# One Trainium2 core, a 16 x 256 token hybrid block: the last three groups' first channel block convolved behind the input projection instead of folded into it

## The chip, the cores and the metric

The kernel runs on one core of one Trainium2 chip. The metric is the time of one execution in microseconds on the device, median of several. The core has a matrix engine (PE, with its weight loads), three elementwise engines (DVE, ACT, POOL) and a queue of DMA issues (SP). Each engine works its own instructions in order, and they wait for each other by semaphores.

## The reference, cut to what matters

Input is x of 16 sequences of 256 tokens with 128 channels, float32. Four layers follow each other with residuals: causal attention, a routed layer of 8 experts, a Mamba mixer with a dense layer behind it, and the experts once more. The change lies in the mixer:

```python
xz = x @ w_in                              # 128 -> 2 * 256 channels
xm, z = jnp.split(xz, 2, axis=-1)
xc = conv(xm, w_conv)                      # per channel, 4 taps over time, 3 zeros ahead of a sequence
xm = silu(xc + b_conv)
proj = xm @ w_xproj                        # dt (64), B (16), C (16)
delta = softplus(dt @ w_dt + b_dt)
h = exp(delta * A) * h + delta * B * xm    # scan over time, N = 16 states
y = (h * C).sum(-1) + xm * Dp
out = (y * silu(z)) @ w_out
```

## The kernel before

Tokens are handled in 8 groups (NG) of 512 (G), two sequences each; channels lie on the 128 partitions, so the 256 inner channels are two blocks (NB), b = 0 and b = 1. Stages: attention; router and experts; then the mixer's input stage, one group after another (`in_proj(g)` on PE); the delta stage, again by group (`to_raw`, `project`, `turned_bc` on PE, `folded` and `softened` on ACT, `projected` and `soft` on DVE); 128 scan steps (group by state, L1289) with the products around them; the output stages. Each engine's order of work is written out by hand in its own block of the program, and that order, with the semaphores, is all that schedules it.

Input stage, group g. DVE joins the experts' rows and makes the norm factors (`joined`, `factors`). ACT scales four 128 x 128 tiles of rows (`mixer_rows`, L722), PE turns them (`turned_group`, L1568) into bank 0, ACT copies them into xaT with scale and bias (`turned_group`, L713). xaT has three zero columns ahead of each sequence. Then:

- Block b = 0 is convolved on PE. `wfold` holds the block's input weights times each of the four taps, and four products over xaT shifted by 0 to 3 columns (L1589) add up in bank 2. ACT takes silu of it straight into xm[:, 0] (L735).
- Block b = 1 is one product (L1597) into bank 3 or 1 (`X1_BANK`, by parity of g). ACT copies it, scaled by the last tap, into `conv_sum` (L739), DVE adds the three earlier taps from the bank (`later_taps`, L1209), and ACT takes silu of the sum one group later (`second_block`, L709).
- z is two products (L1601) into banks 4 and 5, and two silus of ACT (L742) into zs.

PE's order in a group is: four folded products, the turn of the next group, x1, z. `project(0)` (L1580) stands inside group 7. Behind the loop come `to_raw(0)` (L1618, banks 4 and 5, 64 rows of input), a wait for all convolutions, and `project(1)`. ACT's `folded(0)` (L754 to L756) is followed by `second_block(7)`, a table load (L797) and `softened(0)` (L763, L764). DVE does `later_taps(4)` to `later_taps(6)` behind the last factors, then `projected(0)` (L1238), `later_taps(7)`, `projected(1)`.

m_conv counts finished sets of taps, m_x1 and m_xc the silus of the blocks 1 and 0 (m_xc begins at 1), m_taps the scaled copies.

Of the kernel before, what the change touches and what calls it, by code (L numbers as in the profile page):

```python
# [5 lines left out]
P = 128  # L6
# [41 lines left out]
def hybrid_kernel(nc, x_in, qk, ov, ln1_g, ln1_b, w_in, w_conv, b_conv, w_xproj, w_dt, b_dt, A_log, Dp, w_out,  # L48
# [27 lines left out]
    with ExitStack() as ctx:  # L76
# [172 lines left out]
        wconv_s = sb("wconv_s", [P, TAPS])  # L249
# [170 lines left out]
        X1_BANK = (3, 1)  # L420
        SUM_LAG = 3
# [13 lines left out]
        def _(sp):  # L435
# [19 lines left out]
            with nc.allow_non_contiguous_dma(reason="small weights"):  # L455
                sp.wait_ge(s_wide, 1)
                sp.dma_start(Wg_s[:, 0:E], Wg).then_inc(s_router, 16)
                for v, w in ((g1, ln1_g), (b1, ln1_b), (g2, ln2_g), (b2, ln2_b)):
                    ld(v[:, :], w.rearrange("(p a) -> p a", a=1))
                ld(win_s[:, :], w_in)  # L460
                ld(wconv_row[0:1, :, :], w_conv.rearrange("(a c) k -> a k c", a=1))
                ld(wconv_s[:, :], w_conv[P:2 * P, :])
                ld(bconv_s[:, :], b_conv.rearrange("(b p) -> p b", p=P))
                ld(wx_s[:, :, :], w_xproj.rearrange("(b p) r -> p b r", p=P))
                ld(wdt_s[:, :], w_dt)
                ld(bdt_s[:, :], b_dt.rearrange("(b p) -> p b", p=P))
                ld(Aneg[:, :, :], A_log.rearrange("(b p) n -> p b n", p=P))
                ld(Dp_s[:, :], Dp.rearrange("(b p) -> p b", p=P))
                ld(wout_s[:, :, :], w_out.rearrange("(b p) d -> p b d", p=P))
                ld(bff1_s[:, :], b_ff1.rearrange("(c p) -> p c", p=P))  # L470
                ld(bff2_s, b_ff2.rearrange("(a d) -> a d", a=1).broadcast_to([3, D]))
# [152 lines left out]
        def _(act):  # L624
# [82 lines left out]
            def second_block(g):  # L707
                act.wait_ge(m_conv, g + 1)
                A(xm[:, 1, g * G:(g + 1) * G], conv_sum[:, g % 2], ACT.Silu, bias=bconv_s[:, 1:2]).then_inc(m_x1, 1)  # L709

# [19 lines left out]
            for g in range(NG):  # L730
                at = slice(g * G, (g + 1) * G)
                if g + 1 < NG:
                    turned_group(g + 1)
                act.wait_ge(m_xc_ps, g + 1)
                A(xm[:, 0, at], bank[2], ACT.Silu, bias=bconv_s[:, 0:1]).then_inc(m_xc, 1)  # L735
# [3 lines left out]
                A(conv_sum[:, g % 2], bank[X1_BANK[g % 2]], ACT.Copy, scale=wconv_s[:, PAD:TAPS]).then_inc(m_taps, 1)  # L739
# [153 lines left out]
        def _(dve):  # L893
# [308 lines left out]
            def later_taps(g):  # L1202

                acc = conv_sum[:, g % 2].rearrange("p (q t) -> p q t", q=GB)
                x1 = bank[X1_BANK[g % 2]].rearrange("p (q t) -> p q t", q=GB)
                dve.wait_ge(m_taps, g + 1)
                for k in range(PAD - 1, -1, -1):
                    late = PAD - k
                    last = V.scalar_tensor_tensor(out=acc[:, :, late:S], in0=x1[:, :, 0:S - late],  # L1209
                                                  scalar=wconv_s[:, k:k + 1], in1=acc[:, :, late:S], op0=ALU.mult,  # L1210
# [3 lines left out]
                last.then_inc(m_conv, 1)  # L1214
# [166 lines left out]
        def _(pe_):  # L1381
# [192 lines left out]
            def project(g):  # L1574

                pe_.wait_ge(m_x1, g + 1)
                if g > 1:
# [6 lines left out]
            def in_proj(g):  # L1584
                seqs = slice(g * GB, (g + 1) * GB)
                pe_.wait_ge(m_turn.xT, g + 1)
                pe_.wait_ge(m_xc, g + 1)
                for k in range(TAPS):
                    last = mm(bank[2], wfold[:, k, 0:P], xaT[:, seqs, k:k + S], start=(k == 0), stop=(k == TAPS - 1))  # L1589
                last.then_inc(m_xc_ps, 1)  # L1590
                if g + 1 < NG:
# [3 lines left out]
                if g == NG - 1:  # L1595
                    project(0)
                mm(bank[X1_BANK[g % 2]], win_s[:, P:2 * P], xaT[:, seqs, PAD:SP_], start=True,  # L1597
                   stop=True).then_inc(m_x1_ps, 1)
                pe_.wait_ge(m_z, g + 1)
# [107 lines left out]
            pe_.wait_ge(m_xc, NG + 1)  # L1707
            pe_.wait_ge(m_conv, NG)
            for g in range(NG):
                if g + 1 < NG:  # L1710
                    project(g + 1)
                if g > 0:
# [122 lines left out]
```

## Time and profile before

| | us |
|---|---|
| median of 3 runs | 910.09 (909.96 to 910.84) |
| the profiled execution's own time | 910.72 |
| its span, first to last instruction | 908.7 |
| PE busy in the span | 666.0 |
| DVE busy | 683.0 |
| ACT busy | 555.3 |
| POOL busy | 457.8 |

The span is what the trace covers; the execution's own time lies 2.0 us above it. All times in rows are microseconds from the span's start. A timeline merges neighbouring instructions of one line into one row, with the start, the time from the first's start to the last's end, the engine, line, operation, what is written and read, the count, and in brackets the engine's idle time ahead of the row and who ended it.
### The profile page before, as it was taken

What the parts mean: (1) busy time and instruction counts of PE and PEld (TensorE: products, weight loads), DVE (VectorE), ACT (ScalarE), POOL (GpSimd) and SP (SyncE); (2) the same over time, 40 slices, a digit from 0 to 9 for tenths busy, and PEclk for the clock granted to TensorE, in tenths of its full rate; (3) what the DMA queues carried; (4) which work ended last, traced back from release to release, by engine and by line L of the source; (5) the groups of instructions that cost most, each with busy time, mean ns of one, the idle gap of its engine ahead of it and who ended that gap; (6) DMA issues with size and microseconds to landing.
All of it is one profiled execution on the core that took longest, in us unless ns stands there. A gap on an engine that the chain in (4) does not pass through costs nothing.

```text
span 908.7 us, 14486 instructions
## 1 busy us (share of the span) xinstructions
PE 666.0 (73%) x4541; PEld 538.5 (59%) x4542; DVE 683.0 (75%) x1727; ACT 555.3 (61%) x1180; POOL 457.8 (50%) x314
## 2 busy tenths in 40 slices
PE   3997016964999788989898999989899960169600
PEld 2886006862443378878787888878677750068500
DVE  7885882547946699999999999999987668835322
ACT  1565311333768999999999999999455544113200
POOL 4000006737400099899999989898410000067374
PEclk9999556996999899999999999999999985569955
DMA  8000301432100223333333333233400003024333
GB/s 227 13 1 1 93 0 47 110 75 53 35 2 6 40 81 105 101 110 96 109 99 104 106 104 106 95 112 120 128 1 1 1 1 93 0 49 111 73 99 81
DMA packets 61926, 63.37 MB, mean 70 GB/s; under 512 B 9095, under 2 KB 42698, under 8 KB 61866
## 3 DMA queue, kind: packets, MB, share of 16 engines
q1 hardware_dynamic: 57322, 53.30, 19.8%
q0 software_dynamic: 4544, 9.32, 4.7%
q8 instruction: 32, 0.52, 0.2%
q14 instruction: 28, 0.23, 0.1%
HBM read 50.92 MB, written 11.67 MB: 69 GB/s over the span
## 4 chain that ended last, share of the span: by engine, by line
ACT 35%; PE 26%; DVE 16%; POOL 12%; issue 7%; DMA 3%; DVEq 0%; POOLq 0%; SPq 0%; ACTq 0%
ACT work L809 16%; ACT dBuT L792 8%; ACT wfold L792 8%; POOL work L585 7%; POOL r_zs L590 5%; DVE work L1022 4%; PE bank L1756 3%; PE bank L1589 2%; PE bank L1580 2%; PE decay_ps L1618 1%; DMA work<-normed_rows,source 1%; PE decay_ps L1601 1%; PE bank L1744 1%; PE decay_ps L1744 1%; PE decay_ps L1702 1%
## 5 line engine op out<-in xcount | busy, mean ns | idle before, releaser
L1289 DVE TENSOR_TENSOR_SCAN work<-work,decay_ps 128x1024 f32<-128x1024 f32 x128 | 291.2, 2276 | 7.0 <-issue 3.2
L611 POOL TENSOR_TENSOR work<-work,C_bc 128x1024 f32<-128x1024 f32 x86 | 204.0, 2375 | 14.6 <-DVE work L1289 10.8
L585 POOL DMA_INDIRECT work<-normed_rows,source x78 | 74.9, 961 | 270.0 <-DVE source L1123 246.7
L809 ACT ACTIVATE work<-r_delta,Aneg 128x510 f32<-128x510 f32 x256 | 170.8, 721 | 1.6 <-DVE work L1272 1.0
L1672 PE MATMUL bank<-ident,work 128*128 128x128 f32 x1024 | 132.7, 273 | 0.0
L1672 PEld LDWEIGHTS bank<-ident,work 128*128 128x128 f32 x1024 | 115.9, 142 | 0.2 <-POOL work L611 0.2
L611 POOL TENSOR_TENSOR work<-work,win_s 128x1024 f32<-128x1024 f32 x42 | 99.7, 2375 | 7.1 <-DVE work L1289 5.1
L695 ACT ACTIVATE work<-bank 128x256 f32<-128x256 f32 x78 | 30.0, 384 | 91.5 <-PE bank L1528 88.5
L792 ACT ACTIVATE dBuT<-duT,B_T 128x256 f32<-128x256 f32 x192 | 83.6, 508 | 0.0
L792 ACT ACTIVATE wfold<-duT,B_T 128x256 f32<-128x256 f32 x192 | 83.5, 507 | 0.1
L590 POOL DMA_INDIRECT r_zs<-routed_out,pos x64 | 60.7, 949 | 41.6 <-DMA routed_out<-work 22.7
L1654 PE MATMUL decay_ps<-ident,wfold 128*128 128x128 f32 x384 | 55.5, 281 | 24.1 <-ACT wfold L792 19.8
L1654 PEld LDWEIGHTS decay_ps<-ident,wfold 128*128 128x128 f32 x384 | 42.0, 142 | 35.7 <-ACT wfold L792 34.9
L1654 PE MATMUL decay_ps<-ident,dBuT 128*128 128x128 f32 x384 | 55.2, 280 | 6.2 <-ACT dBuT L792 3.2
L1654 PEld LDWEIGHTS decay_ps<-ident,dBuT 128*128 128x128 f32 x384 | 42.0, 142 | 16.5 <-ACT dBuT L792 16.0
L1163 DVE SCALAR_TENSOR_TENSOR X<-r_zs,gate,X 128x128 f32<-128x128 f32 x64 | 18.3, 346 | 42.1 <-DMA r_zs<-routed_out,pos 41.7
L1539 PE MATMUL decay_ps<-r_du,work 128*128 x312 | 43.9, 293 | 5.6 <-ACT work L695 4.7
L1489 PE MATMUL bank<-n_reached,same_expert 128*128 128x3 bf16 x30 | 5.6, 187 | 54.8 <-DVE work L1022 54.8
L1539 PEld LDWEIGHTS decay_ps<-r_du,work 128*128 128x128 f32 x312 | 39.4, 201 | 10.3 <-issue 10.2
L1528 PE MATMUL bank<-work 128*128 128x128 f32 x312 | 42.9, 290 | 2.6 <-DVE work L1143 2.6
L689 ACT ACTIVATE r_zs<-r_zs,rows_p 128x1248 bf16<-128x1248 bf16 x2 | 2.7, 1336 | 67.4 <-DVE r_zs L1112 67.4
L1141 DVE COPY work<-r_du 128x256 f32 x78 | 20.5, 310 | 28.8 <-PE bank L1528 25.9
(280 smaller groups left out, 1417.3 us busy)
## 6 DMA issues: line engine op xcount, KB each, us to landing
C_bc<-routed_out SPq DMA_DIRECT2D x86, 256.0 KB, 3.1
win_s<-routed_out SPq DMA_DIRECT2D x42, 256.0 KB, 3.2
routed_out<-work SPq DMA_DIRECT2D x26, 192.0 KB
normed_rows<-r_zs SPq DMA_DIRECT2D x2, 2048.0 KB, 9.0
X<-in_L_attn_a_input_data SPq DMA_DIRECT2D x4, 512.0 KB, 5.9
r_du<-in_L_ffn_W SPq DMA_DIRECT2D x2, 1024.0 KB, 7.3
r_du<-in_L_ffn_W SPq DMA_DIRECT2D x4, 512.0 KB, 9.1
out<-X SPq DMA_DIRECT2D x8, 256.0 KB, 2.3
```

The lines of the kernel that those rows point to most:

```text
L585: pool.indirect_dma_start(out=xin[:, i % 2, s, :], out_offset=None, in_=normed_rows, in_offset=bass.IndirectOffsetOnAxis(ap=source[:, k:k ...
L590: pool.indirect_dma_start(out=Y[:, j, :], out_offset=None, in_=routed_out, in_offset=bass.IndirectOffsetOnAxis(ap=pos[:, j:j + 1], axis=0) ...
L611: pool.tensor_tensor(h[:, m % 4], h[:, m % 4], col(C_bc[m % 3]).broadcast_to([P, NB, G]), ALU.mult).then_inc(c_hC, 1)
L695: A(rhT[:, s], bank[s][:, 0:F], ACT.Gelu).then_inc(f.h, 1)
L792: last = A(dBuT[m % 2][:, k, :], duT[:, g % 2, k], ACT.Copy, scale=B_T[:, g * GT + k, n:n + 1])
L809: last = A(o, d, ACT.Exp, scale=Aneg[:, b, n:n + 1])
L1022: last = V.tensor_scalar(reached[:, c], probT, cand[:, c:c + 1].bitcast(F32), 0.0, ALU.is_ge, ALU.add, accum_out=n_reached[:, c:c + 1])
L1289: V.tensor_tensor_scan(h[:, m % 4].rearrange("p b t -> p (b t)"), decay[:, m % 2].rearrange("p b t -> p (b t)"), decay_ps[:, m % 2].rearra ...
L1528: last = mm(bank[s][:, c * P:(c + 1) * P], W1x[:, s, c * P:(c + 1) * P], rxT[:, s], start=True, stop=True)
L1539: last = mm(bank[7][:, s * P:(s + 1) * P], rhT[:, s, c * P:(c + 1) * P], W2s[:, bass.ds(who[s], 1), c, :].rearrange("p a d -> p (a d)"), s ...
L1654: tr(decay_ps[:, m % 2, b, k * P:(k + 1) * P], dBuT[m % 2][:, k, b * P:(b + 1) * P], ident[:, :])
L1672: last = mm(bank[k // 2][:, at:at + P], h[:, m % 4, b, k * P:(k + 1) * P], ident[:, :], start=(n == 0 and at == 0), stop=(n == N - 1), is_ ...
```

## The change

For groups 5, 6 and 7 (`UNFOLDED = NG - 3 = 5`) block 0 is handled as block 1 is: one product into its own bank (6, 2 and 7: `X0_BANK`), a copy by ACT into xm[:, 0] scaled by the last tap, three taps by DVE in place in xm[:, 0], and silu in place by ACT in `second_block`. wconv_s holds the taps of both blocks. PE issues the turn of the next group behind x1 and x0 in these groups, ACT's turned copy stands behind the two scaled copies, and the waits on m_conv and m_taps count the new sets. `project` waits for its own group's m_xc; the wait for all convolutions is split, one ahead of `project(1)` and one ahead of `to_raw(1)`, whose banks are 6 and 7. Cut to its core (the line numbers of the changed kernel differ: L1616 is x1, L1619 x0, L1625 z, L1585 the turn, L1598 `project`, L1642 `to_raw`, L1650 `turned_bc`; on ACT L744 and L747 are the copies, L711 and L714 the silus of `second_block`, L718 the turned copy, L727 the rows, L752 z; on DVE L1218 is a tap, L1255 `projected`):

```diff
         X1_BANK = (3, 1)
+        UNFOLDED = NG - 3
+        X0_BANK = {NG - 3: 6, NG - 2: 2, NG - 1: 7}
         SUM_LAG = 3
...
                 ld(wconv_row[0:1, :, :], w_conv.rearrange("(a c) k -> a k c", a=1))
-                ld(wconv_s[:, :], w_conv[P:2 * P, :])
+                ld(wconv_s[:, :, :], w_conv.rearrange("(b p) k -> p b k", p=P))
                 ld(bconv_s[:, :], b_conv.rearrange("(b p) -> p b", p=P))
...
             def second_block(g):
-                act.wait_ge(m_conv, g + 1)
+                act.wait_ge(m_conv, g + 1 + max(0, g - UNFOLDED))
                 A(xm[:, 1, g * G:(g + 1) * G], conv_sum[:, g % 2], ACT.Silu, bias=bconv_s[:, 1:2]).then_inc(m_x1, 1)
+                if g >= UNFOLDED:
+                    act.wait_ge(m_conv, g + 2 + g - UNFOLDED)
+                    A(xm[:, 0, tokens_of(g)], xm[:, 0, tokens_of(g)], ACT.Silu, bias=bconv_s[:, 0:1]).then_inc(m_xc, 1)
...
                 at = slice(g * G, (g + 1) * G)
-                if g + 1 < NG:
+                if g < UNFOLDED:
                     turned_group(g + 1)
-                act.wait_ge(m_xc_ps, g + 1)
-                A(xm[:, 0, at], bank[2], ACT.Silu, bias=bconv_s[:, 0:1]).then_inc(m_xc, 1)
+                    act.wait_ge(m_xc_ps, g + 1)
+                    A(xm[:, 0, at], bank[2], ACT.Silu, bias=bconv_s[:, 0:1]).then_inc(m_xc, 1)
                 if g > 1:
...
                 act.wait_ge(m_x1_ps, g + 1)
-                A(conv_sum[:, g % 2], bank[X1_BANK[g % 2]], ACT.Copy, scale=wconv_s[:, PAD:TAPS]).then_inc(m_taps, 1)
+                A(conv_sum[:, g % 2], bank[X1_BANK[g % 2]], ACT.Copy, scale=wconv_s[:, 1, PAD:TAPS]).then_inc(m_taps, 1)
+                if g >= UNFOLDED:
+                    act.wait_ge(m_xc_ps, g + 1)
+                    A(xm[:, 0, at], bank[X0_BANK[g]], ACT.Copy, scale=wconv_s[:, 0, PAD:TAPS]).then_inc(m_taps, 1)
+                    if g + 1 < NG:
+                        turned_group(g + 1)
                 act.wait_ge(m_z_ps, g + 1)
...
-            def later_taps(g):
-
-                acc = conv_sum[:, g % 2].rearrange("p (q t) -> p q t", q=GB)
-                x1 = bank[X1_BANK[g % 2]].rearrange("p (q t) -> p q t", q=GB)
-                dve.wait_ge(m_taps, g + 1)
+            def taps_of(acc, raw, b):
+
+                acc = acc.rearrange("p (q t) -> p q t", q=GB)
+                raw = raw.rearrange("p (q t) -> p q t", q=GB)
                 for k in range(PAD - 1, -1, -1):
                     late = PAD - k
-                    last = V.scalar_tensor_tensor(out=acc[:, :, late:S], in0=x1[:, :, 0:S - late],
-                                                  scalar=wconv_s[:, k:k + 1], in1=acc[:, :, late:S], op0=ALU.mult,
+                    last = V.scalar_tensor_tensor(out=acc[:, :, late:S], in0=raw[:, :, 0:S - late],
+                                                  scalar=wconv_s[:, b, k:k + 1], in1=acc[:, :, late:S], op0=ALU.mult,
                                                   op1=ALU.add)
...
                         ch.link(last)
-                last.then_inc(m_conv, 1)
+                return last
+
+            def later_taps(g):
+
+                dve.wait_ge(m_taps, g + 1 + max(0, g - UNFOLDED))
+                taps_of(conv_sum[:, g % 2], bank[X1_BANK[g % 2]], 1).then_inc(m_conv, 1)
+                if g >= UNFOLDED:
+                    dve.wait_ge(m_taps, g + 2 + g - UNFOLDED)
+                    taps_of(xm[:, 0, tokens_of(g)], bank[X0_BANK[g]], 0).then_inc(m_conv, 1)
...
                 pe_.wait_ge(m_x1, g + 1)
+                pe_.wait_ge(m_xc, g + 2)
                 if g > 1:
...
                 pe_.wait_ge(m_turn.xT, g + 1)
-                pe_.wait_ge(m_xc, g + 1)
-                for k in range(TAPS):
-                    last = mm(bank[2], wfold[:, k, 0:P], xaT[:, seqs, k:k + S], start=(k == 0), stop=(k == TAPS - 1))
-                last.then_inc(m_xc_ps, 1)
-                if g + 1 < NG:
+                pe_.wait_ge(m_xc, min(g, UNFOLDED) + 1)
+                if g < UNFOLDED:
+                    for k in range(TAPS):
+                        last = mm(bank[2], wfold[:, k, 0:P], xaT[:, seqs, k:k + S], start=(k == 0),
+                                  stop=(k == TAPS - 1))
+                    last.then_inc(m_xc_ps, 1)
                     turned_group(m_turn, g + 1)
...
                    stop=True).then_inc(m_x1_ps, 1)
+                if g >= UNFOLDED:
+                    mm(bank[X0_BANK[g]], win_s[:, 0:P], xaT[:, seqs, PAD:SP_], start=True,
+                       stop=True).then_inc(m_xc_ps, 1)
+                    if g + 1 < NG:
+                        turned_group(m_turn, g + 1)
                 pe_.wait_ge(m_z, g + 1)
...
             to_raw(0)
-            pe_.wait_ge(m_xc, NG + 1)
-            pe_.wait_ge(m_conv, NG)
+            pe_.wait_ge(m_conv, 2 * NG - 1 - UNFOLDED)
             for g in range(NG):
...
                     project(g + 1)
+                if g == 1:
+                    pe_.wait_ge(m_conv, 2 * NG - UNFOLDED)
                 if g > 0:
```

PE, the input stage from z of group 4 to the first product of the delta stage, before (names: win_s, wfold the weights, wx_s of `project`, wdt_s of `to_raw`, decay_ps the banks 4 to 7):

```order
L1601 MATMUL decay_ps<-work,win_s 128x512 x2
L1589 MATMUL bank<-work,wfold 128x512 x4
L1568 MATMUL bank<-ident,work 128x128 x4
L1597 MATMUL bank<-work,win_s 128x512
L1601 MATMUL decay_ps<-work,win_s 128x512 x2
L1589 MATMUL bank<-work,wfold 128x512 x4
L1568 MATMUL bank<-ident,work 128x128 x4
L1597 MATMUL bank<-work,win_s 128x512
L1601 MATMUL decay_ps<-work,win_s 128x512 x2
L1589 MATMUL bank<-work,wfold 128x512 x4
L1580 MATMUL bank<-r_xm,wx_s 96x512 x2
L1597 MATMUL bank<-work,win_s 128x512
L1601 MATMUL decay_ps<-work,win_s 128x512 x2
L1618 MATMUL decay_ps<-work,wdt_s 128x512 x2
```

and in the changed kernel:

```order
L1625 MATMUL decay_ps<-work,win_s 128x512 x2
L1616 MATMUL bank<-work,win_s 128x512
L1619 MATMUL decay_ps<-work,win_s 128x512
L1585 MATMUL bank<-ident,work 128x128 x4
L1625 MATMUL decay_ps<-work,win_s 128x512 x2
L1616 MATMUL bank<-work,win_s 128x512
L1619 MATMUL bank<-work,win_s 128x512
L1585 MATMUL bank<-ident,work 128x128 x4
L1625 MATMUL decay_ps<-work,win_s 128x512 x2
L1598 MATMUL bank<-r_xm,wx_s 96x512 x2
L1616 MATMUL bank<-work,win_s 128x512
L1619 MATMUL decay_ps<-work,win_s 128x512
L1625 MATMUL decay_ps<-work,win_s 128x512 x2
L1642 MATMUL decay_ps<-work,wdt_s 128x512 x2
```

Four products have become x1's neighbour L1619, and the turn L1585 stands behind both in place of ahead of x1.

On DVE, behind each set of three taps of groups 5, 6 and 7 that writes r_du, three that write r_xm follow; `projected(0)` still stands between the sets of group 6 and those of group 7, and `projected(1)` behind all.

ACT, from z of group 7 to the softplus of group 0, before:

```order
L742 ACTIVATE r_zs<-decay_ps 128x512 x2
L709 ACTIVATE r_xm<-r_du,bconv_s 128x512
L754 ACTIVATE work<-decay_ps,bdt_s 128x512
L755 ACTIVATE work<-decay_ps,bdt_s 128x512
L756 ACTIVATE work<-decay_ps,bdt_s 128x512
L709 ACTIVATE r_xm<-r_du,bconv_s 128x512
L797 ACT_TABLE_LOAD
L763 ACTIVATE work<-work 128x1024
L764 ACTIVATE work<-work,one_c 128x1024
```

and in the changed kernel:

```order
L752 ACTIVATE r_zs<-decay_ps 128x512 x2
L711 ACTIVATE r_xm<-r_du,bconv_s 128x512
L714 ACTIVATE r_xm<-r_xm,bconv_s 128x512
L764 ACTIVATE work<-decay_ps,bdt_s 128x512
L765 ACTIVATE work<-decay_ps,bdt_s 128x512
L766 ACTIVATE work<-decay_ps,bdt_s 128x512
L711 ACTIVATE r_xm<-r_du,bconv_s 128x512
L714 ACTIVATE r_xm<-r_xm,bconv_s 128x512
L807 ACT_TABLE_LOAD
L773 ACTIVATE work<-work 128x1024
L774 ACTIVATE work<-work,one_c 128x1024
```

Each silu from r_du (L711) has a silu in place of r_xm (L714) behind it, the second of them ahead of the table load L807.

## Rows read from the trace of the kernel before

**Rows 1.** The page: span, and busy time, share and instructions of each engine.

```profile
span 908.7 us, 14486 instructions
...
PE 666.0 (73%) x4541; PEld 538.5 (59%) x4542; DVE 683.0 (75%) x1727; ACT 555.3 (61%) x1180; POOL 457.8 (50%) x314
```

**Rows 2.** Windows: stretch, its length, busy time of each engine, PEclk, DMA share, GB/s.

```profile
253.00:273.00 20.00, 20.00 (x54) 8.96 (x52) 8.10 (x12) 13.21 (x25) 0.00 (x0) 1.00 0.01 3
...
276.00:280.00 4.00, 4.00 (x7) 1.24 (x6) 0.00 (x0) 3.24 (x5) 0.00 (x0) 0.57 0.00 0
280.00:305.00 25.00, 25.00 (x78) 9.64 (x76) 21.49 (x30) 22.85 (x30) 0.00 (x0) 1.00 0.04 8
321.00:324.00 3.00, 1.46 (x12) 1.33 (x13) 3.00 (x5) 2.91 (x6) 3.00 (x2) 1.00 0.00 0
```

**Rows 3.** Timeline of PE, input stage of groups 4 to 7 and start of the delta stage.

```profile
250.92 1.88 PE L1601 MATMUL decay_ps<-work,win_s 128*128 128x512 f32 x4
252.63 3.60 PE L1589 MATMUL bank<-work,wfold 128*128 128x512 f32 x8
256.07 0.60 PE L1568 MATMUL bank<-ident,work 128*128 128x128 f32 x4
256.50 1.02 PE L1597 MATMUL bank<-work,win_s 128*128 128x512 f32 x2
257.37 1.88 PE L1601 MATMUL decay_ps<-work,win_s 128*128 128x512 f32 x4
...
265.53 3.60 PE L1589 MATMUL bank<-work,wfold 128*128 128x512 f32 x8
268.97 1.88 PE L1580 MATMUL bank<-r_xm,wx_s 128*96 128x512 f32 x4
270.68 1.02 PE L1597 MATMUL bank<-work,win_s 128*128 128x512 f32 x2
271.54 1.88 PE L1601 MATMUL decay_ps<-work,win_s 128*128 128x512 f32 x4
274.60 2.10 PE L1618 MATMUL decay_ps<-work,wdt_s 64*128 64x512 f32 x4 [1.17 <-ACT r_zs L742]
276.63 3.48 PE L1580 MATMUL bank<-r_xm,wx_s 128*96 128x512 f32 x4
...
280.28 1.88 PE L1580 MATMUL bank<-r_xm,wx_s 128*96 128x512 f32 x4
```

**Rows 4.** Timeline of ACT, group 4 to the third `folded`.

```profile
253.80 1.64 ACT L722 ACTIVATE work<-X,offset,factor 128x128 f32<-128x128 f32 x4
255.34 0.71 ACT L709 ACTIVATE r_xm<-r_du,bconv_s 128x512 f32<-128x512 f32 x1
256.71 0.78 ACT L713 ACTIVATE work<-bank,b,g 128x512 f32<-128x512 f32 x1 [0.65 <-PE bank L1568]
...
273.46 1.08 ACT L742 ACTIVATE r_zs<-decay_ps 128x512 f32<-128x512 f32 x2 [0.97 <-PE decay_ps L1601]
...
276.74 0.69 ACT L754 ACTIVATE work<-decay_ps,bdt_s 128x512 f32<-128x512 f32 x1 [1.58 <-PE decay_ps L1618]
...
278.46 0.73 ACT L709 ACTIVATE r_xm<-r_du,bconv_s 128x512 f32<-128x512 f32 x1
...
281.59 1.15 ACT L764 ACTIVATE work<-work,one_c 128x1024 f32<-128x1024 f32 x1
284.11 0.69 ACT L754 ACTIVATE work<-decay_ps,bdt_s 128x512 f32<-128x512 f32 x1 [1.37 <-PE decay_ps L1618]
...
288.28 0.69 ACT L754 ACTIVATE work<-decay_ps,bdt_s 128x512 f32<-128x512 f32 x1 [0.20 <-PE decay_ps L1618]
```

**Rows 5.** Timeline of DVE, taps of groups 3, 4 and 7, first delta sum.

```profile
251.00 4.53 DVE L1209 SCALAR_TENSOR_TENSOR r_du<-bank,wconv_s,r_du 128x510 f32<-128x510 f32 x6 [0.16 <-DVE offset L920]
...
272.52 2.31 DVE L1209 SCALAR_TENSOR_TENSOR r_du<-bank,wconv_s,r_du 128x510 f32<-128x510 f32 x3 [0.95 <-ACT r_du L739]
...
282.84 1.22 DVE L1259 TENSOR_TENSOR r_delta<-work 128x1024 f32<-128x1024 f32 x1
```

More of the change, by code:

```diff
@@ L248, in hybrid_kernel @@
         bconv_s = sb("bconv_s", [P, NB])
-        wconv_s = sb("wconv_s", [P, TAPS])
+        wconv_s = sb("wconv_s", [P, NB, TAPS])
         wx_s = sb("wx_s", [P, NB, R + 2 * N])
```

## The prediction

> **What bounds the kernel now.** The page's head gives a span of 908.7 us, and its first part has PE busy 73% of it, with DVE at 75% [rows 1]; such averages say nothing of one stage, so the stage of the change is read by itself. I first looked for the folded products' line (L1589) in the timeline of PE: one group of input projections takes PE 6.45 us, from 252.63 to 265.53 for two groups, and no row of it has idle time before it [rows 3]. The windows agree: from 253 to 273 PE is busy 20.00 of 20.00 us, ACT 13.21 and DVE 8.10 [rows 2]. So here PE alone is the bound, with room on the two engines to which work is handed. Behind the last group comes a short handover: z products of group 7 start at 271.54 (1.72 us of issue, results at 273.42), ACT's two silus of them run from 273.46 for 1.08, and the next product of PE, `to_raw(0)`, starts at 274.60 after 1.17 us idle [rows 3, 4]. From 280 to 305 PE is busy 25.00 of 25.00 and ACT 22.85 [rows 2]: the delta stage runs at PE's pace with ACT close behind. All that follows hangs on it by semaphores only; no transfer here has a time of its own. The question is then how much earlier `to_raw(0)` and `project(1)` start, and whether ACT and DVE can follow.
>
> **PE, removed and added.** Prices are distances between starts. Four folded products (eight passes) take 256.07 - 252.63 = 3.44 us, so 0.86 each; the one x1 product 0.87, two z products 1.71, four turns 0.43 [rows 3]. A changed group loses 3.44 and gains one product of 0.86: 2.58 less, three times 7.74. That would be all, were PE never kept waiting. It will be, so the stage has to be walked through.
>
> **The walk, with the waits.** ACT's prices: four rows scaled (L722) 1.54 from start to start, a silu or copy of 512 columns 0.57 when another follows at once (278.46 less 276.74 is three of them), its result after 0.69 to 0.73, two z silus 1.08, the turned copy (L713) 0.78 [rows 4]. DVE's three taps are 2.31, six are 4.53, so 2.27 per set [rows 5]. A semaphore from one engine to another costs some 0.05 (DVE ends at 253.27 what ACT or PE may take at 253.3).
> - Group 5. PE is free at 252.63 but x1(5) overwrites the bank that the taps of group 3 read. Those are the first three of the six that start at 251.00 [rows 5], done at 253.3: a wait of 0.7 that the folded products covered. x1 and x0 then run to 255.07. The turn of group 6 needs its rows, which ACT scales from 253.80 to 255.44 [rows 4]: PE waits 0.4. Turns and z end their issue at 257.65. On ACT the silu of group 3 starts at 255.34 as now, then the two copies (256.1 and 256.7) and the turned copy, done at 258.0.
> - Group 6. PE waits 0.4 for that turned copy (258.07), issues x1 and x0 to 259.8, waits 0.75 for the rows of group 7 (ACT: z silus of group 5 from 257.9, rows to 260.5), turns and z to 262.7.
> - Group 7. PE waits 0.4 for the turned copy (263.1), then project(0), x1, x0 and z, 1.72 + 0.86 + 0.86 + 1.72, with no wait: 268.28.
>
> Now the same point is 271.54 + 1.72 = 273.26 [rows 3]. The difference is 5.0 us: 7.74 less waits of 0.7 + 0.4 + 0.4 + 0.75 + 0.4 = 2.7. The z silus and the 1.17 us of idle time behind them stay, since ACT is free at 267.5; `to_raw(0)` starts at 269.6 in place of 274.60, **4.97 earlier**.
>
> **DVE.** Nine more taps, 6.8 us, in a stretch where it has 11.9 free [rows 2]. By the copies above: x1(5) 256.8 to 259.1, x0(5) to 261.4, x1(6) 261.9 to 264.15, x0(6) to 266.4, proj copy of group 0 to 267.1, x1(7) to 269.4, x0(7) to 271.7. PE asks for the set that ends at 269.4 before `project(1)` (at 271.6) and for the last one before `to_raw(1)` (at 277.1, from 282.1 now): 2.2 and 5.4 us to spare. Nothing is priced here.
>
> **ACT.** Three folded silus become three silus from SBUF (0.73 each now for the same form, L709 [rows 4]) and three copies come on top. Two of the new silus lie before `to_raw(0)` ends. The third is queued behind `folded(0)` and ahead of the table load, so the exp and ln of group 0 come 0.57 later against PE; they would end at 278.3 in place of 282.74. ACT now waits until 284.11 for `to_raw(1)` of PE, with 1.37 idle [rows 4], and moved by 4.97 that is 279.14: 0.8 left. DVE's first delta sum, which starts at 282.84 behind that ln [rows 5], comes 0.5 late against PE and catches up in its own gaps. Cost nothing; were the cover gone, 0.57. The larger load of wconv_s is still one DMA in the same queue, issued with the first weights, and its first user comes behind the whole router and expert stage.
>
> **The clock, which no row settles.** The granted clock is 1.00 (2.4 GHz) from 253 to 273 and 0.57 from 276 to 280, where it fell to 1.2 GHz after the 1.17 us of idle and products that use 64 of the array's rows; `project(1)` took 3.48 us where `project(2)` took 1.88 [rows 2, 3]. The change puts five gaps of 0.4 to 0.75 before it. The nearest row is the start of the scan, 321 to 324: PE busy 1.46 of 3.00, about half of it, and the clock stays at 1.00 [rows 2]. Between 253.3 and 263 PE will be busy some 80%, so I take no fall there. The fall at 276 may return at its new place (sum as it stands) or not; then PE gains 1.6 more, of which ACT lets 0.8 through. Bounds: from -4.4 (neither kernel's usual run has the fall, and ACT's 0.57 shows) to -5.8.
>
> The Trainium skill speaks against the change here: "TensorE: Matmul & The Clock Gate", section "A second HAM failure mode: psum-queue depth-cycling", says that short idle times between groups of matmuls, through the cycling of PSUM banks, let the clock swing between its two levels. The scan's row above does not bear it out, the fall at 276 does. By that rule the sum would lose some 1.6 for each swing.
>
> **Sum.** The profiled execution took 910.72, its span 908.7 and 2.0 around it: 910.72 - 4.97 = 905.75. The median of the runs shown is 0.63 lower, 910.09, and I subtract from that: 905.1. A measurement of this kernel can tell about 0.2%, 1.8 us, from no change.
>
> **Rivals.**
> - *The low clock fills the stretch: slower.* If the gap at 252.6 and those that follow bring the clock down and it stays there until `to_raw(0)`, PE's 12.9 us of work from 253.35 to 268.28 takes twice that, by the 3.48 against 1.88 [rows 3]. The 2.0 us of waits vanish in it, so z(7) is issued by 279.2 in place of 273.26: 5.9 later, 916.0. It decides from some 10 to 14 us at 1.2 GHz. For it: the fall at 276. Against it: the scan's start, and that the gaps here are shorter, with all 128 rows in use between them. 3%.
> - *Single falls.* PE's gaps at banks and turned copies bring the clock down once or twice in the shortened stretch, each at the price of `project(1)`, 3.48 - 1.88 = 1.6 [rows 3]: 906.7 to 908.3. For and against it stand the same two rows, 276 and 321. 8%. The Trainium skill's section named above would have this case.
> - *ACT's queue hands over later than I walked it.* The path now goes PE, ACT, PE twice per group; if each of the six handovers costs 0.3 more, the gain is 3.2: 906.9. For it: ACT has 0.65 idle before a turned copy, so it is bound to PE's moment [rows 4]. Against: every price is a row. 5%.
> - *No difference.* If ACT's idle times ahead of its first two `folded` steps, 1.58 and 1.37 [rows 4], were no waiting for PE but latencies that stay, and the three new copies (1.7) came on top, of 4.97 only 0.3 would be left: 909.8. Against: the second time it is ready at 282.74 and starts within 0.1 of the end of PE's products; PE leads. 3%.
> - *More than forecast.* The fall at 276 goes and the waits for ACT are half as long as walked (1.0 less): 903.3. 3%.
> - The forecast, 904.3 to 905.7 by the bounds: 78%.
>
> **How the numbers follow.** Range 903.6 to 907.3: the forecast's bounds widened by 0.7 for the spread of runs, handovers and part of the single falls; outside are the slow case, no difference, and the ends of the others. Faster by over 0.2%: forecast, more, handovers and most of the single falls, 93%. Within 0.2%: 4%. Slower: 3%.
>
> **What will show it.** L1616 to L1625 of groups 5 to 7 in PE's timeline with idle times of 0.7, 0.4, 0.4, 0.75, 0.4 and releasers DVE taps (first) and ACT (the rest); z(7) starting near 266.6, `to_raw(0)` near 269.6 (both with z(4) at 250.92, as now); DVE busy some 15 us between 253 and 273; ACT's idle before the second `folded` down from 1.37 to 0.8; clock 1.00 from 253 to 268. Wrong would be: any window there at 0.5, an idle time of PE over 1 us, PE waiting for taps at `project(1)`, or `to_raw(0)` 5 us early with the end not moved.

## The result

| | before | changed |
|---|---|---|
| median of 7 runs, us | 910.09 | 905.85 |
| profiled execution's span, us | 908.7 | 904.0 |

The ratio is 0.9951, with a 95% interval of 0.9940 to 0.9962: 3.5 to 5.5 us less. The forecast was 905.1 with 903.6 to 907.3. One of the changed kernel's seven runs took 1776.12 us, which no trace explains; it is counted in the median of 905.85 and not in the ratio, and the other six (904.23 to 907.09) have a median of 905.42, 4.67 less than before.

The page of the changed kernel, span and busy times (the row of before is in [rows 1]):

```profile
span 904.0 us, 14462 instructions
...
PE 656.2 (73%) x4523; PEld 533.0 (59%) x4524; DVE 689.5 (76%) x1736; ACT 557.0 (62%) x1183; POOL 457.6 (51%) x314
```

PE lost 9.8 us of busy time: nine products of 0.86 gone (7.7), `project(1)` at the full clock (1.5), and some 0.6 that was not followed up. DVE gained 6.5 (nine taps, forecast 6.8). Windows of the changed kernel, columns as in [rows 2]:

```profile
253.00:273.00 20.00, 17.16 (x44) 6.60 (x42) 17.58 (x25) 16.99 (x32) 0.00 (x0) 1.00 0.01 2
276.00:280.00 4.00, 4.00 (x13) 1.46 (x12) 1.51 (x4) 3.94 (x5) 0.00 (x0) 1.00 0.09 21
280.00:305.00 25.00, 23.55 (x75) 9.29 (x74) 22.77 (x30) 24.40 (x35) 0.00 (x0) 1.00 0.10 23
```

From 253 to 273 PE was busy 20.00 of 20.00 before and is now busy 17.16, DVE went from 8.10 to 17.58 and ACT from 13.21 to 16.99. The clock is 1.00 from 253 to 305, with the gaps in it and behind them. The timeline of PE from z of group 4 on, to be laid beside [rows 3]:

```profile
252.64 1.88 PE L1625 MATMUL decay_ps<-work,win_s 128*128 128x512 f32 x4
255.16 1.10 PE L1616 MATMUL bank<-work,win_s 128*128 128x512 f32 x2 [0.64 <-DVE r_du L1218]
256.09 1.02 PE L1619 MATMUL decay_ps<-work,win_s 128*128 128x512 f32 x2
257.22 0.66 PE L1585 MATMUL bank<-ident,work 128*128 128x128 f32 x4
...
259.80 1.13 PE L1616 MATMUL bank<-work,win_s 128*128 128x512 f32 x2 [0.21 <-ACT work L718]
260.76 1.02 PE L1619 MATMUL bank<-work,win_s 128*128 128x512 f32 x2
262.29 0.66 PE L1585 MATMUL bank<-ident,work 128*128 128x128 f32 x4 [0.51 <-ACT work L727]
...
264.88 1.96 PE L1598 MATMUL bank<-r_xm,wx_s 128*96 128x512 f32 x4 [0.21 <-ACT work L718]
266.67 1.02 PE L1616 MATMUL bank<-work,win_s 128*128 128x512 f32 x2
...
268.39 1.88 PE L1625 MATMUL decay_ps<-work,win_s 128*128 128x512 f32 x4
271.44 1.98 PE L1642 MATMUL decay_ps<-work,wdt_s 64*128 64x512 f32 x4 [1.17 <-ACT r_zs L752]
273.35 1.96 PE L1598 MATMUL bank<-r_xm,wx_s 128*96 128x512 f32 x4
```

Each L1616 behind an idle time is x1 waiting: 0.64 for the taps of group 3, 0.21 for the turned copy of group 6; the turn L1585 of group 7 waits 0.51 for its rows, `project(0)` 0.21 for the turned copy of group 7. The turn of group 6 (257.22) has no idle time in its row, but starts 0.27 later than back to back (256.09 + 0.86 = 256.95): the fifth wait, for rows. From z(4) to z(7) pass 15.75 us, where before 20.62 passed (250.92 to 271.54 in [rows 3]): 4.87 less. The same 1.17 of idle time stands before `to_raw(0)`, and then `project(1)` takes 1.96, not 3.48.

ACT in the changed kernel, the first steps of the delta stage, beside [rows 4]:

```profile
275.80 0.73 ACT L714 ACTIVATE r_xm<-r_xm,bconv_s 128x512 f32<-128x512 f32 x1
...
279.98 0.67 ACT L764 ACTIVATE work<-decay_ps,bdt_s 128x512 f32<-128x512 f32 x1
...
283.84 0.66 ACT L764 ACTIVATE work<-decay_ps,bdt_s 128x512 f32<-128x512 f32 x1
...
287.79 0.69 ACT L764 ACTIVATE work<-decay_ps,bdt_s 128x512 f32<-128x512 f32 x1
...
291.90 0.69 ACT L764 ACTIVATE work<-decay_ps,bdt_s 128x512 f32<-128x512 f32 x1
```

The idle time of 1.37 before the second `folded` (279.98) is gone altogether. The next two come after 3.86 and 3.95, until PE's 4.11 is reached at 291.90.

DVE's last two sets of taps, of x1 and x0 of group 7:

```profile
268.65 2.30 DVE L1218 SCALAR_TENSOR_TENSOR r_du<-bank,wconv_s,r_du 128x510 f32<-128x510 f32 x3
270.87 2.30 DVE L1218 SCALAR_TENSOR_TENSOR r_xm<-decay_ps,wconv_s,r_xm 128x510 f32<-128x510 f32 x3
```

**Where the 4.7 us of the spans come from.** The input stage as a whole starts later in this execution, so I count from a point that no variant touches, the start of the folded products of group 3, to the first scan. Before:

```profile
239.73 3.60 PE L1589 MATMUL bank<-work,wfold 128*128 128x512 f32 x8
```

```profile
318.77 2.29 DVE L1289 TENSOR_TENSOR_SCAN work<-work,decay_ps 128x1024 f32<-128x1024 f32 x1 [2.86 <-PE decay_ps L1659]
```

and changed:

```profile
241.46 3.60 PE L1608 MATMUL bank<-work,wfold 128*128 128x512 f32 x8
```

```profile
314.16 2.29 DVE L1306 TENSOR_TENSOR_SCAN work<-work,decay_ps 128x1024 f32<-128x1024 f32 x1 [2.86 <-PE decay_ps L1683]
```

That is 79.04 before and 72.70 now, 6.34 less. Against it stand 1.73 us more ahead of group 3. The rest of the span makes 0.09 less. So the stage gave more than the spans show, and part of both differences had to be sorted out by runs.

### The profile page after: what moved, and what is told of

It reads as the page before. It is cut to its first block, busy times and chain, and to the rows that moved or that the text cites. A ratio compares the mean times of both kernels' runs of the same rounds, so it can differ in the third digit from the quotient of the medians.

```text
span 904.0 us, 14462 instructions
## 1 busy us (share of the span) xinstructions
PE 656.2 (73%) x4523; PEld 533.0 (59%) x4524; DVE 689.5 (76%) x1736; ACT 557.0 (62%) x1183; POOL 457.6 (51%) x314
## 4 chain that ended last, share of the span: by engine, by line
ACT 36%; PE 24%; DVE 17%; POOL 12%; issue 7%; DMA 2%; DVEq 0%; POOLq 0%; SPq 0%; ACTq 0%
ACT work L819 16%; POOL work L587 8%; ACT dBuT L802 8%; ACT wfold L802 8%; POOL r_zs L592 5%; DVE work L1032 4%; PE bank L1781 3%; PE bank L1769 1%; PE decay_ps L1769 1%; PE decay_ps L1726 1%; PE bank L1608 1%; PE bank L1525 1%; PE decay_ps L1642 1%; DVE work L1306 1%; PE bank L1598 1%
```

## The experiments

Eleven variants, and the changed kernel once more (e9), in three sets (e1 to e4, e5 to e8, e9 to e12), each with its own runs of before on the same chip (medians 909.91, 910.20 and 910.18). "z(7)" and "scan" are the starts of z of group 7 and of the first scan, in us behind the start of group 3's folded products.

| | median | ratio (95%) | z(7) | scan | `project(1)` |
|---|---|---|---|---|---|
| before (profile at hand) | 910.09 | | 31.81 | 79.04 | 3.48 |
| changed (profile at hand) | 905.85 | 0.9951 (0.9940 to 0.9962) | 26.93 | 72.70 | 1.96 |
| e1 wide load | 909.12 | 0.9994 (0.9985 to 1.0002) | 31.81 | 77.38 | 1.96 |
| e2 one group | 906.72 | 0.9964 (0.9951 to 0.9978) | 29.23 | 74.98 | 1.96 |
| e3 two groups | 906.57 | 0.9960 (0.9947 to 0.9973) | 28.30 | 74.06 | 1.96 |
| e4 four groups | 906.83 | 0.9962 (0.9949 to 0.9974) | 27.04 | 72.81 | 1.96 |
| e5 before, filled | 909.34 | 0.9992 (0.9981 to 1.0002) | 31.81 | 77.38 | 1.96 |
| e6 changed, filled | 904.79 | 0.9937 (0.9923 to 0.9950) | 26.93 | 72.70 | 1.96 |
| e7 rows first | 904.78 | 0.9937 (0.9921 to 0.9953) | 26.17 | 71.94 | 1.96 |
| e8 free bank | 904.59 | 0.9936 (0.9921 to 0.9950) | 26.94 | 72.71 | 1.96 |
| e9 changed again | 904.27 | 0.9939 (0.9926 to 0.9953) | 26.93 | 72.70 | 1.96 |
| e10 z first | 903.56 | 0.9930 (0.9917 to 0.9944) | 25.21 | 71.73 | 1.96 |
| e11 both | 902.90 | 0.9923 (0.9910 to 0.9936) | 24.45 | 70.98 | 1.96 |
| e12 four, all edits | 905.44 | 0.9949 (0.9936 to 0.9962) | 26.61 | 73.14 | 1.96 |

(In e10 to e12 z of group 7 stands ahead of x1 and x0, so z(7) compares only among them.) z(7) and scan repeat to 0.01 or 0.02 us from one run to another with the same stage (e6, e8, e9), while single times of one kernel differ by 2 us. So what a variant does to the stage is read there, and the ratio tells that it reaches the end: for each of e2 to e4 and e6 to e12 the interval of the ratio holds what its scan gains on 77.38, the value of e1 and e5 (e3: 3.32 in 2.5 to 4.8; e11: 6.40 in 5.8 to 8.2).

**e1, the larger load alone.**

```diff
-        wconv_s = sb("wconv_s", [P, TAPS])
+        wconv_s = sb("wconv_s", [P, NB, TAPS])
...
-                ld(wconv_s[:, :], w_conv[P:2 * P, :])
+                ld(wconv_s[:, :, :], w_conv.rearrange("(b p) k -> p b k", p=P))
```

> The kernel before with the larger load of wconv_s alone (both blocks' taps, read at block 1). In the profile of the changed kernel the stages ahead of the input stage ran 1.7 us later (folded products of group 1 at 227.66 in place of 225.93), and its time fell by less (4.2 in the median) than the stage did (6.3). Theory A, the load costs nothing and that offset is chance of the run: time within 0.5 us of before, the start of group 1 anywhere from 225 to 229. Theory B, the load or the shifted memory layout costs 1.7: slower by 1.7, group 1 at 227.6 again.

The 227.66 and the 1.7 in it are loosely read: the start of group 1 in the changed kernel is 226.80, and 1.73 is the offset at group 3. Measured: no slower, group 3 at 239.91 (239.73 before): theory A. It is by luck a control for the clock too, since the order of work is that of before and the fall is missing:

```profile
274.77 1.98 PE L1618 MATMUL decay_ps<-work,wdt_s 64*128 64x512 f32 x4 [1.17 <-ACT r_zs L742]
276.68 1.96 PE L1580 MATMUL bank<-r_xm,wx_s 128*96 128x512 f32 x4
```

Same idle time of 1.17, same products, `project(1)` 1.96. So this order of work does not bring the fall each time, and its price in the first scan is 79.04 - 77.38 = 1.66. I take it for chance of the execution; a second profile of before itself, which would show it directly, was not taken, and e1 differs from before in that one load.

The same trace tells what the 1.37 of ACT's idle time in [rows 4] was. Without the fall there is none before the second `folded`, although the order of work is that of before:

```profile
281.64 1.15 ACT L764 ACTIVATE work<-work,one_c 128x1024 f32<-128x1024 f32 x1
282.70 0.67 ACT L754 ACTIVATE work<-decay_ps,bdt_s 128x512 f32<-128x512 f32 x1
```

ACT waited there because the fall had made PE late.

Where the 1.73 came from shows in windows of the attention stage. Before, then changed, then e4:

```profile
20.00:27.00 7.00, 5.66 (x22) 4.90 (x23) 6.03 (x28) 1.61 (x7) 2.88 (x9) 0.52 0.41 46
27.00:34.00 7.00, 6.75 (x45) 5.57 (x45) 5.63 (x26) 4.45 (x17) 0.00 (x0) 0.99 0.00 0
```

```profile
20.00:27.00 7.00, 3.08 (x22) 2.75 (x23) 5.98 (x28) 1.76 (x8) 2.85 (x9) 1.00 0.40 47
27.00:34.00 7.00, 7.00 (x40) 6.14 (x41) 4.27 (x19) 3.17 (x11) 0.00 (x0) 0.76 0.00 0
```

```profile
20.00:27.00 7.00, 3.05 (x22) 2.72 (x23) 6.00 (x28) 1.92 (x8) 2.87 (x9) 0.94 0.40 47
27.00:34.00 7.00, 7.00 (x31) 6.28 (x32) 3.54 (x16) 2.69 (x10) 0.00 (x0) 0.57 0.00 0
```

Up to there the three programs differ in nothing but the wider load of wconv_s. The clock is low for some microseconds in each, and where that comes in the dense stretch from 27 to 34 (0.76 and 0.57 in place of 0.99), the router's first product starts at 74.2 and 75.1 in place of 72.7. It is no effect of the change: e9, the very program of the changed kernel, has 0.76 in the first of the windows and 1.00 in the second,

```profile
20.00:27.00 7.00, 4.76 (x22) 4.12 (x23) 5.96 (x28) 1.97 (x8) 2.83 (x9) 0.76 0.48 48
27.00:34.00 7.00, 6.75 (x45) 5.50 (x46) 5.71 (x26) 4.45 (x16) 0.00 (x0) 1.00 0.00 0
```

its router's first product starts at 72.6, and its group 3 at 239.97 where the first profile of the same program had 241.46.

**e2, e3, e4: one, two and four groups.** `UNFOLDED` is NG - 1, NG - 2 and NG - 4; in e4 also

```diff
-        X0_BANK = {NG - 3: 6, NG - 2: 2, NG - 1: 7}
+        X0_BANK = {NG - 4: 7, NG - 3: 6, NG - 2: 2, NG - 1: 7}
...
-                    pe_.wait_ge(m_conv, g - 1)
+                    pe_.wait_ge(m_conv, g - 1 + max(0, g - 2 - UNFOLDED))
```

> Group 7 alone unfolded. Walk by the waits: no wait is uncovered in this group (its turned copy, its rows and its bank are ready), so z(7) comes 2.58 us earlier against group 1's start than before (43.0 after it in place of 45.6), over half of the 4.9 that three groups give. Rival, a fixed net gain per group (4.9 / 3): 1.6. Time: 2.6 less than before if project(1) has the same clock, up to 4 less if the fall at project(1) goes.

> Groups 6 and 7 unfolded. Walk: PE waits 1.1 for the rows of group 7, which ACT scales behind the z silus of group 5, and 0.4 for the turned copy, so z(7) comes 3.6 earlier than before against group 1's start (42.0 after it). Rival, a fixed net gain per group: 3.2.

> Groups 4 to 7 unfolded (x0 of group 4 in bank 7, waits on m_conv counted accordingly). Walk: a fourth group adds 2.58 less 1.1 for rows and 0.4 for the turned copy, z(7) some 6 us earlier than before (39.6 after group 1's start). DVE gets 2.3 more behind its last factors and ends x0(7)'s taps near the time that PE asks for them at to_raw(1). Rival, DVE becomes the bound: PE waits for taps at project(1) by 1 us or more, and to_raw(1) comes no earlier than with three groups.

Group 1 proved a poor mark (between it and group 3 PE waits for rows of group 2, 0.69 in the profile of before and 1.54 in that of the changed kernel), hence group 3. One group: z(7) 2.58 earlier, to the hundredth what four products less one give with no wait; the fixed gain per group (1.6) is out. Two groups: 3.51 earlier (walk 3.6, rival 3.2), PE waiting 0.98 for the rows of group 7 and 0.21 for the turned copy. Three groups: 4.88. So the groups give 2.58, 0.93 and 1.37: the waits eat about half of the third and two thirds of the second. Four groups missed: 4.77, less than three, where I had walked 6. PE's timeline in e4:

```profile
251.85 0.66 PE L1585 MATMUL bank<-ident,work 128*128 128x128 f32 x4 [0.98 <-ACT work L727]
...
256.22 1.10 PE L1616 MATMUL bank<-work,win_s 128*128 128x512 f32 x2 [1.99 <-DVE r_du L1218]
...
263.03 0.66 PE L1585 MATMUL bank<-ident,work 128*128 128x128 f32 x4 [0.98 <-ACT work L727]
...
266.07 1.96 PE L1598 MATMUL bank<-r_xm,wx_s 128*96 128x512 f32 x4 [0.66 <-ACT work L718]
```

Neither my walk nor its rival had the place: x1(5) waits 1.99 for the taps of group 3, which DVE starts only behind its last norm factors (from 253.76), while PE has come there earlier. The wait of 0.98 for rows, which e3 has once, comes twice, and the last turned copy costs 0.66. `project(1)` waits for no taps, against the rival, but DVE is busy 19.16 of 20.00 from 253 to 273 in this run, so that its queue is the bound in one place at least. Whether its order or its load costs this run alone can't tell.

**e5, e6: the idle time filled.** In before, and in the changed kernel with `m_conv` 8 and bank 3:

```diff
+            pe_.wait_ge(m_xc, NG + 1)
+            mm(bank[2], win_s[:, 0:P], xaT[:, (NG - 1) * GB:NG * GB, PAD:SP_], start=True, stop=True)
             pe_.sem_inc(m_raw, 2)
```

> The kernel before with one more product of 512 columns, result unused, into bank 2 behind z(7), in the 1.17 us that PE idles there. In the profile of before the clock fell there and project(1) took 3.48; in e1's, the same order of work, it took 1.96, and the first scan came 1.66 earlier against group 3's folded products. Theory A, chance: the fall comes in some executions of before and not in others; filled, it never comes, the first scan is 77.4 after group 3's folded products, and the median falls by 1.66 times the share of runs with the fall, 0.3 to 1.3. Theory B, the fall belongs to before in every run and its absence is part of what the change won: median 1.6 lower. Theory C, the fall is rare: no difference.

> The changed kernel with the same product into bank 3 behind its z(7). None of the profiles with unfolded groups shows the fall. If its usual run has none either, time and first scan (72.7 after group 3's folded products) stay as they are, within 0.3. If the fall comes by chance here too, the median is lower by 0.3 to 1.3.

The filled kernel before has the scan at 77.38, as e1 without filling. Its median is 0.86 under that of before in its set, with an interval that takes in no change. That fits the fall as chance in some of before's runs. The interval alone (it ends at 0.9981, 1.7 us) would allow theory B, the fall in every run; e1 speaks against that, with before's own order and no fall. So do the times of e3 and e4: were the fall in every run of before and in none of theirs, they would be 4.98 and 6.23 faster (79.04 less 74.06 and 72.81), and their intervals end at 4.8 and 4.6. Theory C is not excluded: how often the fall comes is not settled. In the changed kernel the filler moves nothing: scan 72.70, and the time 904.79 against 904.27 for e9.

**e7, rows first.**

```diff
+                if UNFOLDED - 1 <= g and g + 2 < NG:
+                    mixer_rows(g + 2)
                 act.wait_ge(m_z_ps, g + 1)
...
-                if g + 2 < NG:
+                if g < UNFOLDED - 1:
                     mixer_rows(g + 2)
```

> The changed kernel with ACT scaling the next rows (mixer_rows of groups 6 and 7) ahead of the z silus in place of behind them. My walk: PE's waits for rows (0.3 and 0.5 in the profile) vanish, but z(6) then waits for the later silus of z(5) and the turned copy of group 7 comes behind z: z(7) only 0.6 to 0.8 earlier, first scan likewise. Rival, the rows are all that matters: 1.1 or more. Rival, ACT's order was right already: no gain.

z(7) and scan are 0.76 earlier, as walked. In PE's timeline the waits for rows are gone. That for the taps of group 3 stays (0.80), and the turned copy has taken over from the rows, as one wait of 0.59 before `project(0)`:

```profile
259.41 0.60 PE L1587 MATMUL bank<-ident,work 128*128 128x128 f32 x4
259.96 1.98 PE L1627 MATMUL decay_ps<-work,win_s 128*128 128x512 f32 x4
262.54 1.96 PE L1600 MATMUL bank<-r_xm,wx_s 128*96 128x512 f32 x4 [0.59 <-ACT work L718]
```

The time of this run, 904.78, can't show 0.76 beside e6 and e8; the stage does.

**e8, a free bank.** x1(5) into bank 7 (`X1_BANK = (3, 1, 3, 1, 3, 7, 3, 1)`, taken by g) and its wait left out for g = 5, since nobody reads that bank.

> The changed kernel with x1 of group 5 in bank 7, which is free, so that PE need not wait for the taps of group 3 (0.64 idle in the profile). If that wait lies on the path: z(7) 0.6 earlier. By the walk it does not: the rows of group 6 are ready at the same moment as before and ACT's copies stand behind the silu of group 3, which wants those taps too; PE's idle time moves to the turn of group 6, z(7) and the time stay within 0.1 and 0.3.

```profile
252.85 1.02 PE L1616 MATMUL decay_ps<-work,win_s 128*128 128x512 f32 x2
...
255.71 0.66 PE L1585 MATMUL bank<-ident,work 128*128 128x128 f32 x4 [0.98 <-ACT work L727]
```

The wait of 0.64 for taps is gone, and 0.98 for ACT's rows stands before the turn, which in the changed kernel comes only 0.27 later than back to back (256.09 to 257.22, less 0.86); z(7) moved by 0.01. A wait with a releaser in the profile need not be on the path: behind it stood another, and the turn could start no earlier.

**e9, the changed kernel again.**

> The changed kernel itself, once more, beside the next three. Its first scan is again 72.7 after group 3's folded products. The last runs (filled, free bank) took 5.4 to 5.6 less than before with the very same stage, where the first measurement of the changed kernel gave 4.2: if clock falls in the attention stage, which come by chance, made that difference, this run's ratio lies between 0.9936 and 0.9951; if the filler or the bank is worth something, it stays at 0.995.

0.9939, between the first measurement and e6 to e8, with the stage the same to 0.01. The intervals of the two measurements of this kernel overlap (0.9940 to 0.9962, 0.9926 to 0.9953), and the 4.2 of the expectation is 4.67 by the six runs of the section on the result. The filler and the bank are worth nothing that shows.

**e10, e11: z of group 7 first, alone and with rows first.** The z products and silus become functions, called ahead of x1 in group 7; of the edit:

```diff
-        X1_BANK = (3, 1)
+        X1_BANK = (3, 1, 3, 1, 3, 1, 3, 6)
...
+                if g == NG - 1:
+                    z_silus(g)
...
-                    pe_.wait_ge(m_conv, g - 1)
+                    pe_.wait_ge(m_conv, g if g == NG - 1 else g - 1)
                 if g == NG - 1:
                     project(0)
+                    z_products(g)
...
-            pe_.wait_ge(m_conv, 2 * NG - 1 - UNFOLDED)
+            pe_.wait_ge(m_conv, 2 * NG - 2 - UNFOLDED)
```

> The changed kernel with z of group 7 on PE ahead of x1 and x0, its silus ahead of the copies on ACT, x1(7) in bank 6, and project(1) no longer waiting for the last taps. Walk: the z silus run under x1 and x0, to_raw(0) starts 1.3 earlier with no idle time before it; ACT, the bound from there, gets its first softplus done 0.8 earlier and then keeps 3.86 a group until it has caught up with PE: first scan 0.8 to 1.3 earlier (71.4 to 71.9). Rival: the last taps now end 1.5 later and the silu of x0(7) waits for them ahead of the table load: no gain.

> Both edits: rows ahead of the z silus (0.76 won alone) and z of group 7 first. They act at different places of ACT's order, so they add: first scan 70.7 to 71.2 after group 3's folded products, time 1.5 to 2 less than the changed kernel. If the taps on DVE have become the bound of the handover, the second adds nothing: 71.4 or more.

```profile
264.50 1.88 PE L1614 MATMUL decay_ps<-work,win_s 128*128 128x512 f32 x4
...
267.08 1.02 PE L1636 MATMUL decay_ps<-work,win_s 128*128 128x512 f32 x2
268.03 1.98 PE L1656 MATMUL decay_ps<-work,wdt_s 64*128 64x512 f32 x4
```

`to_raw(0)` (268.03) follows x0(7) without idle time. Alone the edit brings the scan 0.97 earlier, both bring 1.72, and 0.97 + 0.76 = 1.73: they add. DVE begins to matter at the handover: in e11 ACT's silu of x0(7) waits 0.18 for its taps:

```profile
272.68 0.72 ACT L714 ACTIVATE r_xm<-r_xm,bconv_s 128x512 f32<-128x512 f32 x1 [0.18 <-DVE r_xm L1226]
```

e11 is the fastest: its 6 runs lie between 902.17 and 903.75, those of e9 in the same set between 903.93 and 905.82, 1.4 less in the medians where 1.5 to 2 was expected. It is some 7 us under before.

**e12, four groups with both edits, and the taps of group 3 ahead of the join of group 7 on DVE.**

```diff
                 joined(g)
+                if g == NG - 2:
+                    later_taps(g - 3)
                 joined(g + 1)
                 factors(g, 2)
-                if g > 2:
+                if 2 < g < NG - 2:
                     later_taps(g - 3)
```

> Groups 4 to 7 unfolded, both edits, and the taps of group 3 ahead of the last join on DVE, since with four groups PE idled 1.99 for them behind the norm factors. Walk: that wait goes, and ACT, which needs some 5.1 to 5.7 for an unfolded group, is the bound: first scan 70.0 to 70.6. Rival: DVE, with eight sets of taps behind the factors, is the bound: first scan no earlier than e11's.

A miss: 73.14, later than three groups with nothing else, as the rival had it. ACT's timeline:

```profile
256.40 1.65 ACT L727 ACTIVATE work<-X,offset,factor 128x128 f32<-128x128 f32 x4 [2.95 <-DVEq L1218]
```

The taps that I moved up push the norm factors of groups 6 and 7 behind, ACT waits 2.95 for them and PE 2.62 for the rows. Both orders on DVE lose (in e4 the taps come late, here the factors), and in neither has DVE an idle time over 0.7 us between 241.5 and 256. So a fourth group asks more of DVE in this stretch than it can give in either order. Starting its chain of joins and factors earlier, which waits 1.71 for gathered rows at 225.36 in e4, was not tried.

## Why the prediction was right

- *PE is the bound of the input stage, with room on ACT and DVE.* Right; one group gave exactly 2.58 (e2).
- *The walk: 7.74 less waits of 2.7, 5.0 for z(7).* Measured 4.88. The five waits came in the order and at nearly the sizes forecast: as distances between starts 0.81, 0.27, 0.44, 0.67 and 0.45, where 0.7, 0.4, 0.4, 0.75 and 0.4 stood. The releasers are those named, except that the row of the second shows none (ACT's rows end 0.05 ahead of it, at 257.17). Idle times in the rows are shorter by some 0.2 than these distances, because a product's end overlaps the next one's start. Left out of the walk was that a product behind a wait takes up to 0.1 more to the next start (three times here, 0.25 in all). e3, e7 and e8, walked in the same way, came out within 0.1. The walk failed where I took DVE's order for granted (e4, e12).
- *DVE priced at nothing.* Right: the last two sets start at 268.65 and 270.87 in the changed kernel and end at 270.95 and 273.17, 2.4 ahead of `project(1)` (273.35) and 4.1 ahead of `to_raw(1)` (277.29), which wait for them. DVE is busy 17.58 from 253 to 273, not some 15, because the stage stands 1.73 later in this execution (16.09 from 254.73 to 274.73). In e11 the last set begins to touch ACT's silu.
- *ACT: 0.57 covered by 1.37 of idle time.* Right only where the fall is there: it had made that idle time, as e1 shows. The third silu is where I put it (275.80). With the fall absent on both sides, e5 against the changed kernel, the gain is 4.88 at `project(2)`, 4.27 at the second `folded` and 4.68 at the first scan. So the silu does show, with 0.61, and ACT, which needs 3.86 a group where PE needs 4.11, makes up 0.41 of it.
- *The clock.* No low clock in the stretch (1.00 from 253 to 273), in any of the profiles with gaps: the slower rival and that of single falls are out. But the row that I set against them, 321 to 324, was read too kindly. The clock does not stay at 1.00 there, it has just come back:

```profile
318.00:321.00 3.00, 2.88 (x13) 2.37 (x12) 2.23 (x2) 2.91 (x7) 2.92 (x2) 0.55 0.00 0
```

It is 0.50 from 312 to 318 in before, and a stretch like it, with 0.50 from 309 to 318, stands ahead of the first scan in the changed kernel too. It makes no difference between them: DVE's first scan is held up for 2.86 in both. So that no fall came was right, while the reason given for it was weak. The Trainium skill, "TensorE: Matmul & The Clock Gate", section "A second HAM failure mode: psum-queue depth-cycling", would have the clock swing under such gaps; 17.16 busy of 20.00 at 1.00 does not agree. The fall at `project(1)` was treated as something that each kernel has or has not. By e1 and e5 it is most likely chance. Forecast 4.97 took it as present on both sides, which no profile shows; the mechanism gives 4.68 without it, and 6.34 with it in before alone. That 4.97 and 4.68 lie so close is partly luck: the case that was summed did not come, and the case that came was the lower bound, priced at 4.4.
- *The step that was mis-sized:* "PE gains 1.6 more, of which ACT lets 0.8 through", the cap of 5.8. The gain in that case was 6.34, which is 4.68 and the whole 1.66 of the fall. I had read ACT's readiness at one step, where its own pace of 3.86 closes 0.25 a group in the steps behind.
- *The sum.* 4.97 from the median of before; measured 4.24 by the medians of seven, 4.67 by the six runs (interval 3.5 to 5.5), and 5.9 in e9's set, by ratio 0.9939 (4.3 to 6.7). Both intervals hold the 4.68 of the stage. The range's upper end, 907.3, is 1.6 above the bound of 905.7, not the 0.7 that its sentence names; the result does not hang on it.

## What to carry to other kernels

Where one engine is the bound and its neighbours have room, moving a product to them is worth its full price only where no wait is uncovered by it (here the last group alone). For each further group walk the queue of each engine and look for what it now waits for: here rows, a turned copy and a bank took back about half to two thirds, and in a fourth group everything. Before removing a wait, look at what stands ready behind it: the 0.64 for a bank was worth nothing, while changing the order of two steps on ACT and moving one pair of products brought 1.7. Measure such changes between two fixed instructions in the trace when the time of a whole execution wanders by more than they bring.

## What the runs showed of the hardware

- The same order of work, with the same 1.17 us of idle time and products on 64 rows behind it, met the clock at 1.2 GHz in one execution (before, `project(1)` 3.48) and at 2.4 GHz in another (e1, 1.96).
- The clock in the first 34 us differs from execution to execution: 0.99, 0.76 and 0.57 in the window from 27 to 34 (before, changed, e4), and with it the start of the router, by up to 2.4 us. Between the two profiles of the changed kernel, 0.76 and 1.00 there (the second is e9), the start of group 3 differs by 1.49 (241.46, 239.97) and the execution's time by 1.65 (906.09, 904.44). The Trainium skill, "TensorE: Matmul & The Clock Gate", section "What's actually happening", says that the monitor runs free of the kernel's start, so that one kernel has more slow matmuls at its start in one run than in another; the two profiles of one program agree that it varies, while no run here shows the reason.
- A product that starts behind a wait takes more to the next start: x1 0.93 and 0.96 (255.16 to 256.09, 259.80 to 260.76) where back to back it is 0.86, `project(0)` 1.79 (264.88 to 266.67) for 1.71.
